# A fused cross-attention and expert kernel: first steps reordered with warming products, rank products one step later, keys spread behind VectorE's normalisation

## The chip, the cores and the metric

One core of one Trainium2 chip. The metric is the device time of the whole program in microseconds (us), the median of three runs. One more execution was recorded by the hardware profiler; all rows shown here come from that one.

## The reference, cut to what matters

The kernel computes one gated cross-attention layer and one gated mixture-of-experts layer over 2048 tokens (32 sequences of 64) of width 128, all in float32:

```python
x = x + tanh(g_xattn) * attention(layernorm(x), ctx, ctx, mask)   # 16 heads of 8
x = x + tanh(g_ffn) * experts(layernorm(x))                        # 8 experts, each token goes to one
...
scores = Q @ K^T / sqrt(8); scores[mask == 0] = -1e9; attn = softmax(scores); out = (attn @ V) @ w_o + b_o
...
logits = (x @ w_red) @ (wg / max(norm(wg), 1e-4)).T
gates = softmax(logits); idx = argmax(gates); scores = gates[idx]
h = gelu(x @ w1[idx] + b1[idx]); out = (h @ w2[idx] + b2[idx]) * scores
```

## The kernel before, in words

The 2048 tokens are 16 tiles of 128 rows, two sequences to a tile. Every engine has its own hand-written instruction stream, and semaphores order the streams against each other; within a stream everything runs in the order written. The order of the attention half comes from one loop over steps, `attention_steps`, with `base` from -4 to 16. In each step every engine works on several tiles at different stages: `step.tile(k)` is tile `base + k`, or nothing where there is no such tile. I write "step 8" for base 8.

The stages of one tile t, with the engine and the line of each:

- VectorE takes the statistics of its rows (L818, L823), GpSimd (POOL in the profile) turns the variance into a reciprocal root with two short operations (L404, L408), and VectorE writes the normalised rows `xn_sb` (L854). All three happen in step t - 3.
- TensorE transposes `xn_sb` (L1019), ScalarE (ACT) copies the result to `xT` (L526), and TensorE projects queries, keys and values (L998, L999, L1001) in step t - 2. ScalarE copies these out with their biases (`kT` L542, `qT` L543, `v_st` L566).
- GpSimd spreads the keys of the tile over four heads into `k_st` (L417) in step t - 1. For this it waits only for the copies of ScalarE and for the scores of tile t - 2, whose buffer it takes.
- In step t TensorE writes the mask into the scores' banks (L1067) and adds the scores in two halves (L1080); between the halves it does the transpose of `xn_sb` of tile t + 2. VectorE takes the row maxima (L829) and subtracts them (L835), ScalarE takes the exponential (L554).
- In step t + 1 TensorE transposes the probabilities (L1090), ScalarE copies them (`probsT` L534), and TensorE weighs the values (L1126) and sums the probabilities (L1133).
- In steps t + 2 and t + 3 follow VectorE's reciprocal (L806) and product (L699), the output projection (L1023), the bias added by GpSimd (`add_bias`, L440) and the residual (L705). In step t + 3 VectorE normalises the new rows (`x2n`, L719), in step t + 4 TensorE transposes them (L1027) and finds the eight logits (L1031).

Tiles are gated in groups: tiles 0 to 3, 4 to 7, 8 and 9, 10, 11, 12 and 13, 14, 15. When the last tile of a group has its logits, in step last + 5, VectorE finds the top logit (L727, L731), a one-hot of the chosen expert (L737 to L747), and TensorE counts how many tokens chose each expert before this one (`find_ranks`, L1042 to L1046), at the end of that same step, behind `find_logits` (L1031). In the step after it VectorE turns the ranks into a row number (`place`, L751 to L780), and GpSimd scatters the finished rows to DRAM by that number (L456). `SCATTERS` says in which steps: two tiles each in steps 10, 11, 14, 15 and 16, one in front of GpSimd's powers and one behind them.

After the attention the experts run: rows are loaded back from DRAM, 23 chunks of 128 rows go through two products (L1197, L1218), and GpSimd scatters the results to the output (L495). The change does not touch this half.

Around the first steps: TensorE's stream does in step 0 first the transpose and projection of tile 2, then `setup()` (four products for the gate and the attention's bias, L968 to L973), and only then the scores of tile 0. `keep_warm` (L984) issues products whose result nobody reads. VectorE's setup functions run at the ends of steps -3 to 1. The SyncE queue (SP) loads the inputs: `load_gates` in step -2 and `load_rest` (the bias b2 and the rows of tiles 4 to 15, `x_all[:, 4:NT]`, L321) in step -1, each behind `load_columns` (the context of a tile, L341), which waits for a projection. ScalarE's queue clears the rows in DRAM in four transfers in steps 0 to 3 (L577).

The end of TensorE's step, where logits and ranks stand:

```python
if tx:
    if g:
        pe.wait_ge(logits_read, g.n + 1)
    ...
    find_logits(tx)
if g:
    find_ranks(g)
```

Of the kernel before, what the change touches and what calls it, by code (L numbers as in the profile page):

```python
# [32 lines left out]
P = 128  # L33
# [45 lines left out]
def flamingo_block(nc, x, ctx_T, mask, gates_x_ffn, w_q, w_k, w_v, qkv_b, w_o, b_o, w_red, wg, w1_b1, w2, b2, out):  # L79
# [35 lines left out]
    with ExitStack() as stack:  # L115
# [53 lines left out]
        stats1, stats2 = sb("stats1", [P, 6]), sb("stats2", [P, 6])  # L169
        mv1 = sb("mv1", [P, 2])  # L170
        veps1, veps2 = sb("veps1", [P, 1]), sb("veps2", [P, 2])
        rstd1 = sb("rstd1", [P, 1])
# [101 lines left out]
        WARM_AT_END, WARM_BEHIND_SCORES, WARM_FOR_PROJECTIONS, WARM_IN_DRAIN, WARM_BEFORE_EXPERTS = {-2: 4, -1: 4, 0: 4}, 4, 4, 10, 80  # L274
        LD_QKV, LD_GATE, LD_EXPERTS, CONSTS = 3 * 16, 3 * 16, NT * 16, 5
        FILLS = {0: (0, 6), 1: (6, 11), 2: (11, 16), 3: (16, FILL_PIECES)}
# [37 lines left out]
        def _(sp):  # L314
# [3 lines left out]
            def load_rest():  # L318

                sp.dma_start(b2_all[:], b2.rearrange("(o e) d -> o (e d)", o=1).to_broadcast([P, E * D])).then_inc(ld_bias, 16)  # L320
                sp.dma_start(x_all[:, 4:NT, :], xt[:, 4:NT, :]).then_inc(ld_x[2], 16)  # L321

# [3 lines left out]
            sp.dma_start(x_all[:, 2:4, :], xt[:, 2:4, :]).then_inc(ld_x[1], 16)  # L326
            sp.dma_start(wo_sb[:], w_o).then_inc(ld_wo, 16)
            sp.dma_start(bo_row[:], b_o.rearrange("(o d) -> o d", o=1)).then_inc(ld_wo, 16)

            def load_gates():  # L330
                sp.dma_start(wg_sb[:], wg).then_inc(ld_gate, 16)
                sp.dma_start(gates[:], gates_x_ffn.rearrange("(o n) -> o n", o=1).to_broadcast([P, 2])).then_inc(ld_gate, 16)
                sp.dma_start(wred_sb[:], w_red).then_inc(ld_gate, 16)
# [9 lines left out]
            def attention(step):  # L343
# [11 lines left out]
                if step.base == -2:  # L355
                    load_gates()
                if step.base == -1:
                    load_rest()
# [20 lines left out]
        def _(pool):  # L379
# [21 lines left out]
            def layer_norm_power(t, variance, veps, rstd, mv_done, veps_done, rstd_done, rstd_read):  # L401
# [4 lines left out]
                if t.follows(1) and rstd_read:  # L406
                    pool.wait_ge(rstd_read, t.n)
# [52 lines left out]
            def attention(step):  # L460
                first, second = SCATTERS.get(step.base, (None, None))
                t = step.tile(1)
                if t:
                    spread_keys(t)
# [8 lines left out]
                t = step.tile(3)  # L473
                if t:
                    layer_norm_power(t, mv1[:, 1:2], veps1[:], rstd1[:], mv1_done, veps1_done, rstd1_done, xn_done)
# [136 lines left out]
        def _(dve):  # L612
# [16 lines left out]
            def setup_projections():  # L629
                by_head = "p (d f g) -> p g f d"  # L630
# [170 lines left out]
            def attention(step):  # L801
# [11 lines left out]
                if t1:  # L813
                    if not t1.follows(1):
                        dve.wait_ge(ld_x[0], 16)
                    elif t1.n in (2, 4):
                        dve.wait_ge(ld_x[t1.n // 2], 16)
# [146 lines left out]
        def _(pe):  # L964
# [86 lines left out]
            def attention(step):  # L1051
# [101 lines left out]
                if g:  # L1153
                    find_ranks(g)
# [119 lines left out]
```

## Time and profile before

| | us |
|---|---|
| median of three runs | 183.98 (183.81 to 184.01) |
| the profiled execution | 183.82 |
| its span, first to last instruction | 182.1 |
| around the span in that execution | 1.72 |

How to read it: the profiled execution is 0.16 us under the median. Engines are PE (TensorE products), PEld (its weight loads), DVE (VectorE), ACT (ScalarE), POOL (GpSimd) and SP (SyncE). In a row of the timeline the columns are start, duration, engine, line, operation, output and inputs with their shapes, the count of merged instructions, and in brackets the idle time of that engine before it with what ended it. A group of several products is shown with the pipeline's end, so it looks longer than the time from its start to the next product.

### The profile page before, as it was taken

How to read it: one execution, taken by the hardware profiler on the slowest of the kernel's cores; microseconds unless marked ns; L12 is line 12 of the kernel's file. 1: busy time of each engine (PE TensorE's matmuls, PEld its weight loads, DVE VectorE, ACT ScalarE, POOL GpSimd, SP SyncE). 2: the span in 40 equal slices, each digit the busy share in tenths (PEclk: the TensorE clock that was granted, in tenths of full speed). 3: DMA queues.
4: the chain of work that ended last, by engine and by line, in shares of the span. 5: the costliest groups of instructions: out<-in, count | busy, mean ns of one | idle time of the engine just before them, and what ended most of it. 6: DMA issues, size and time to landing. Idle time of an engine off the chain costs nothing.

```text
span 182.1 us, 5731 instructions
## 1 busy us (share of the span) xinstructions
PE 154.4 (85%) x1959; PEld 121.9 (67%) x1959; DVE 134.2 (74%) x463; ACT 99.2 (54%) x319; POOL 89.2 (49%) x155
## 2 busy tenths in 40 slices
PE   0478889999999979979989897677699999999960
PEld 0455437767776747638657665566599999999960
DVE  6532549999999999998988889987425576766620
ACT  2051147877777777647728534141176766675730
POOL 4342513465555546678523844765024544554552
PEclk9999999999999999988988999999999999999996
DMA  3119365899222221132700001011403222120000
GB/s 105 47 23 246 122 243 137 279 297 314 86 58 76 72 78 40 60 96 61 253 11 2 33 16 34 30 35 47 116 9 88 61 76 74 52 63 27 22 10 0
DMA packets 15374, 15.91 MB, mean 87 GB/s; under 512 B 2395, under 2 KB 12640, under 8 KB 15346
## 3 DMA queue, kind: packets, MB, share of 16 engines
q1 hardware_dynamic: 10914, 8.51, 17.1%
q10 hardware_dynamic: 3184, 4.90, 8.0%
q0 software_dynamic: 1248, 2.14, 3.6%
q8 instruction: 16, 0.26, 0.6%
q14 instruction: 12, 0.10, 0.3%
HBM read 8.71 MB, written 7.30 MB: 88 GB/s over the span
## 4 chain that ended last, share of the span: by engine, by line
PE 45%; DVE 23%; issue 14%; POOL 4%; DMA 2%; ACT 1%; POOLq 1%; DVEq 1%; ACTq 0%
PE ps_PT L1218 9%; PE ps_S L1080 8%; PE ps_T L1197 6%; PE ps_PT L1090 5%; PE ps_QKV L1197 5%; DVE under_max L835 5%; DVE row_max L829 4%; DVE recip L806 3%; PE ps_O L1133 2%; PE ps_S L1067 2%; DVE xn_sb L854 2%; POOL out_dram L495 2%; PE ps_O L1126 2%; POOL token_rows L456 1%; PE ps_QKV L998 1%
## 5 line engine op out<-in xcount | busy, mean ns | idle before, releaser
L495 POOL DMA_INDIRECT out_dram<-res,idx x23 | 22.5, 976 | 30.1 <-DVE idx L929 26.9
L534 ACT COPY probsT<-ps_PT 128x512 f32<-128x512 f32 x32 | 17.5, 588 | 20.7 <-PE ps_PT L1090 19.7
L829 DVE TENSOR_REDUCE row_max<-ps_S 128x8 f32<-128x512 f32 x32 | 20.3, 677 | 6.2 <-PE ps_S L1080 6.2
L1218 PE MATMUL ps_PT<-w_sb,hidT 128*128 (+1 forms) x184 | 24.3, 276 | 0.0
L1080 PE MATMUL ps_S<-k_st,qT 32*64 32x256 f32 x256 | 23.7, 443 | 0.3
L417 POOL TENSOR_TENSOR k_st<-kT,own_head 128x512 f32<-128x512 f32 x16 | 16.7, 1042 | 14.6 <-ACT qT L543 14.0
L1218 PEld LDWEIGHTS ps_PT<-w_sb,hidT 128*128 128x128 f32 x184 | 22.3, 192 | 0.1
L835 DVE TENSOR_TENSOR under_max<-ps_S,row_max 128x512 f32<-128x512 f32 x32 | 20.5, 681 | 0.0
L554 ACT ACTIVATE probs<-under_max 128x512 f32<-128x512 f32 x32 | 19.2, 633 | 2.0 <-DVE under_max L835 1.6
L1090 PEld LDWEIGHTS ps_PT<-ident,probs 128*128 128x128 f32 x128 | 15.8, 156 | 6.7 <-issue 6.7
L1090 PE MATMUL ps_PT<-ident,probs 128*128 128x128 f32 x128 | 20.1, 307 | 0.0
L456 POOL DMA_INDIRECT token_rows<-x_all,slot x16 | 16.4, 1025 | 6.2 <-issue 5.0
L594 ACT COPY tokT<-ps_S 128x128 f32<-128x128 f32 x23 | 6.1, 266 | 20.8 <-PE ps_S L1205 20.8
L955 DVE SCALAR_TENSOR_TENSOR res<-ps_PT,tok 128x128 f32<-128x128 f32 x23 | 8.1, 350 | 11.1 <-PE ps_PT L1218 10.6
L806 DVE RECIPROCAL recip<-ps_O 128x128 f32<-128x128 f32 x15 | 14.2, 949 | 2.3 <-PE ps_O L1133 2.3
L404 POOL TENSOR_SCALAR veps<-x_all 128x1 f32<-128x1 f32 x16 | 3.1, 191 | 21.3 <-DVE x_all L713 21.0
L939 DVE COPY w_now<-w_sb 128x516 f32 x15 | 7.1, 472 | 7.8 <-issue 7.8
L566 ACT COPY v_st<-ps_QKV 64x64 f32<-64x64 f32 x60 | 12.2, 204 | 1.1
L1080 PEld LDWEIGHTS ps_S<-k_st,qT 32*64 32x64 f32 x256 | 7.1, 140 | 7.7 <-issue 2.7
L984 PE MATMUL ps_PT<-before_bf,ident_bf 128*128 128x128 bf16 x146 | 10.9, 229 | 1.3 <-issue 1.3
L542 ACT ACTIVATE kT<-ps_QKV,qk_bias 128x128 f32<-128x128 f32 x16 | 5.9, 368 | 10.8 <-issue 6.4
L1126 PE MATMUL ps_O<-probsT,v_st 128*32 128x64 f32 x512 | 10.5, 222 | 0.7 <-ACT probsT L534 0.5
(179 smaller groups left out, 358.5 us busy)
## 6 DMA issues: line engine op xcount, KB each, us to landing
token_rows<-zeros ACTq DMA_DIRECT2D x3, 1092.5 KB, 7.1
w_sb<-in_w_b_dram SPq DMA_DIRECT2D x8, 258.0 KB, 3.8
w_sb<-in_w_dram SPq DMA_DIRECT2D x8, 256.0 KB, 3.6
tok<-token_rows SPq DMA_DIRECT2D x23, 66.5 KB, 1.8
token_rows<-zeros ACTq DMA_DIRECT2D x1, 1311.0 KB, 6.3
cT<-in_ctx_T_dram SPq DMA_DIRECT2D x16, 64.0 KB, 2.2
x_all<-in_x_dram SPq DMA_DIRECT2D x1, 768.0 KB, 7.1
b_all<-in_b_dram SPq DMA_DIRECT2D x1, 512.0 KB, 5.1
```

The lines of the kernel that those rows point to most:

```text
L417: nc.gpsimd.tensor_tensor(k_st[t.of(2)][:].rearrange("p (b h k) -> p b h k", b=BT, h=HG), kT[t.of(2)][:].rearrange("p (b k) -> p b k", b=B ...
L456: nc.gpsimd.indirect_dma_start(rows_dram, bass.IndirectOffsetOnAxis(ap=slot[:, t.n:t.n + 1], axis=0), row_column(t, 0, ROW), None, bounds_ ...
L495: nc.gpsimd.indirect_dma_start(out_rows, bass.IndirectOffsetOnAxis(ap=idx[:, j.n:j.n + 1], axis=0), res[j.of(4)][:], None, bounds_check=TO ...
L534: nc.scalar.copy(probsT[:, cols], ps_PT[:, cols]).then_inc(PT_read, 1)
L554: nc.scalar.activation(probs[:, cols], under_max[:, cols], ACT.Exp).then_inc(probs_ready, 1)
L806: nc.vector.reciprocal(recip[:], ps_O[:, P:2 * P]).then_inc(recip_done, 1)
L829: nc.vector.reduce_max(row_max[:, half * HP:half * HP + HP], ps_S[:, half * 512:half * 512 + 512].rearrange("p (h k) -> p h k", k=S), AX_X ...
L835: nc.vector.tensor_tensor(under_max[:, half * 512:half * 512 + 512].rearrange("p (h k) -> p h k", k=S), ps_S[:, half * 512:half * 512 + 51 ...
L1080: ins = nc.tensor.matmul(ps_S[b * S:b * S + S, first:first + HG * S], qT[t.of(2)][rows, b * S:b * S + S], k_st[t.of(2)][rows, b * HG * S:( ...
L1090: ins = nc.tensor.transpose(ps_PT[:, r * P:r * P + P], probs[:, r * P:r * P + P], ident[:])
L1197: ins = nc.tensor.matmul(ps_H[j.of(2)][:, cols], w1_of(j)[:, cols], tokT[j.of(2)][:], start=True, stop=True)
L1218: ins = nc.tensor.matmul(ps_Y[j.of(2)], hidT[j.of(2)][:, c * P:c * P + P], w2_sb[:, bass.ds(e, 1), c, :].rearrange("p o d -> p (o d)"), st ...
```

## The change

Of the parts, in the order of the diff:

- Statistics and reciprocal root of tile t are taken in step t - 4 instead of t - 3, in two sets of buffers; the normalised rows are still written in step t - 3.
- Warming products: 18 at TensorE's start, 3 behind each transpose in steps before 0, 8 instead of 4 at the end of step 0; the 4 behind the first scores go.
- The clearing of the rows is cut into seven transfers of three pieces, in steps 1 to 7, instead of four transfers in steps 0 to 3.
- SP issues the loads of the gate, of w_o and of `x_all[:, 4:NT]` at its start, without a wait; b2 goes to step 8.
- GpSimd spreads the keys of tile t + 1 in step t only when VectorE has written the normalised rows of tile t + 2, which it does at the end of its step t - 1; this holds where t + 2 is a tile and t is at least 1.
- VectorE's `setup_order` comes a step before the other projections' setup, and `setup_output` goes from the end of step -1 to the end of step 0.
- TensorE's step 0 starts with the scores of tile 0; the transpose of tile 2 stands between their halves as in all other steps, its projection and `setup()` behind them. `setup_rest` goes to step 1.
- `find_ranks` of a group moves from the end of its step to the middle of the next one, behind the projection; for the fifth group, behind the loop.

```diff
-        WARM_AT_END, WARM_BEHIND_SCORES, WARM_FOR_PROJECTIONS, WARM_IN_DRAIN, WARM_BEFORE_EXPERTS = {-2: 4, -1: 4, 0: 4}, 4, 4, 10, 80
+        WARM_AT_FIRST, WARM_FOR_COPY, WARM_AT_END, WARM_FOR_PROJECTIONS, WARM_IN_DRAIN, WARM_BEFORE_EXPERTS = 18, 3, {-2: 4, -1: 4, 0: 8}, 4, 10, 80
         LD_QKV, LD_GATE, LD_EXPERTS, CONSTS = 3 * 16, 3 * 16, NT * 16, 5
-        FILLS = {0: (0, 6), 1: (6, 11), 2: (11, 16), 3: (16, FILL_PIECES)}
+        FILLS = {step: (3 * step - 3, 3 * step) for step in range(1, FILL_PIECES // 3 + 1)}
         ps_H = [ps_T, ps_QKV]
...
-            def load_rest():
-
-                sp.dma_start(b2_all[:], b2.rearrange("(o e) d -> o (e d)", o=1).to_broadcast([P, E * D])).then_inc(ld_bias, 16)
-                sp.dma_start(x_all[:, 4:NT, :], xt[:, 4:NT, :]).then_inc(ld_x[2], 16)
-
             sp.dma_start(cT[1][:], ctx_T[1]).then_inc(ld_c[1], 16)
             for half in range(2):
                 sp.dma_start(mask_sb[half * S:half * S + S], mask).then_inc(ld_mask, 16)
             sp.dma_start(x_all[:, 2:4, :], xt[:, 2:4, :]).then_inc(ld_x[1], 16)
+            sp.dma_start(wg_sb[:], wg).then_inc(ld_gate, 16)
+            sp.dma_start(gates[:], gates_x_ffn.rearrange("(o n) -> o n", o=1).to_broadcast([P, 2])).then_inc(ld_gate, 16)
+            sp.dma_start(wred_sb[:], w_red).then_inc(ld_gate, 16)
             sp.dma_start(wo_sb[:], w_o).then_inc(ld_wo, 16)
             sp.dma_start(bo_row[:], b_o.rearrange("(o d) -> o d", o=1)).then_inc(ld_wo, 16)
-
-            def load_gates():
-                sp.dma_start(wg_sb[:], wg).then_inc(ld_gate, 16)
-                sp.dma_start(gates[:], gates_x_ffn.rearrange("(o n) -> o n", o=1).to_broadcast([P, 2])).then_inc(ld_gate, 16)
-                sp.dma_start(wred_sb[:], w_red).then_inc(ld_gate, 16)
+            sp.dma_start(x_all[:, 4:NT, :], xt[:, 4:NT, :]).then_inc(ld_x[2], 16)
 
             def load_columns(step):
                 t = step.tile(4)
@@ -352,10 +346,8 @@
                     else:
                         sp.dma_start(w2_sb[:, e].rearrange("p c d -> p (c d)"),
...
-                if step.base == -2:
-                    load_gates()
-                if step.base == -1:
-                    load_rest()
+                if step.base == 8:
+                    sp.dma_start(b2_all[:], b2.rearrange("(o e) d -> o (e d)", o=1).to_broadcast([P, E * D])).then_inc(ld_bias, 16)
 
...
-                if t.follows(1) and rstd_read:
-                    pool.wait_ge(rstd_read, t.n)
+                if t.follows(2) and rstd_read:
+                    pool.wait_ge(rstd_read, t.n - 1)
...
                 if t:
+                    if t.follows(2) and step.tile(2):
+                        pool.wait_ge(xn_done, t.n + 2)
...
-                t = step.tile(3)
-                if t:
-                    layer_norm_power(t, mv1[:, 1:2], veps1[:], rstd1[:], mv1_done, veps1_done, rstd1_done, xn_done)
+                t = step.tile(4)
+                if t:
+                    own = slice(t.of(2), t.of(2) + 1)
+                    layer_norm_power(t, mv1[t.of(2)][:, 1:2], veps1[:, own], rstd1[:, own], mv1_done, veps1_done, rstd1_done, xn_done)
...
+            def setup_order():
                 dve.wait_ge(ident_ready, 1)
                 nc.vector.tensor_copy(by_head_cols[:].rearrange("p (g f d) -> p g f d", g=NG, f=HG),
                                       ident[:].rearrange(by_head, g=NG, f=HG)).then_inc(order_ready, 1)
+
+            def setup_projections():
                 dve.wait_ge(ld_qkv, LD_QKV)
                 nc.vector.tensor_scalar(wq_s[:].rearrange("p (g f d) -> p g f d", g=NG, f=HG), wq_sb[:].rearrange(by_head, g=NG, f=HG),
...
+                if tn:
+                    if not tn.follows(1):
                         dve.wait_ge(ld_x[0], 16)
-                    elif t1.n in (2, 4):
-                        dve.wait_ge(ld_x[t1.n // 2], 16)
-                    nc.vector.bn_stats(stats1[:], x_all[:, bass.ds(t1.n, 1), :].rearrange("p o d -> p (o d)")).then_inc(stats1_done, 1)
+                    elif tn.n in (2, 4):
+                        dve.wait_ge(ld_x[tn.n // 2], 16)
+                    nc.vector.bn_stats(stats1[tn.of(2)][:], x_all[:, bass.ds(tn.n, 1), :].rearrange("p o d -> p (o d)")).then_inc(stats1_done, 1)
                 if t2:
                     row_mean(t2)
-                if t1:
-                    dve.wait_ge(stats1_done, t1.n + 1)
-                    nc.vector.bn_aggr(mv1[:], stats1[:]).then_inc(mv1_done, 1)
+                if tn:
+                    dve.wait_ge(stats1_done, tn.n + 1)
+                    if tn.follows(2):
+                        dve.wait_ge(xn_done, tn.n - 1)
+                    nc.vector.bn_aggr(mv1[tn.of(2)][:], stats1[tn.of(2)][:]).then_inc(mv1_done, 1)
 
                 t = step.tile(0)
                 if t:
...
+                if step.base == -4:
+                    setup_order()
                 if step.base == -3:
                     setup_projections()
                 if step.base == -2:
                     setup_mask()
                 if step.base == -1:
                     setup_gate()
+                if step.base == 0:
                     setup_output()
                 if step.base == 1:
                     setup_routing()
...
+            pe.wait_ge(consts, CONSTS)
+            keep_warm(WARM_AT_FIRST)
...
-                first_scores = step.base == 0
-                if first_scores or not step.tile(0):
+                if not step.tile(0):
                     transpose_x(step)
-                if first_scores:
-                    project(step)
-                    setup()
+                    if step.tile(2):
+                        keep_warm(WARM_FOR_COPY)
                 t = step.tile(0)
                 if t:
...
-                            if not first_scores:
-                                transpose_x(step)
+                            transpose_x(step)
                             pe.wait_ge(S_half, t.n + 1)
...
-                if first_scores:
-                    setup_rest()
-                    keep_warm(WARM_BEHIND_SCORES)
-                elif step.tile(2):
+                if step.tile(2):
                     project(step)
+                    if step.base == 0:
+                        setup()
+                    if step.base == 1:
+                        setup_rest()
                 elif step.tile(0):
 
                     pe.wait_ge(v_read, 4 * NT)
                     keep_warm(WARM_FOR_PROJECTIONS, ps_QKV)
+                if completes(step.tile(-6)):
+                    find_ranks(completes(step.tile(-6)))
                 to, tx = step.tile(-2), step.tile(-4)
...
-                if g:
-                    find_ranks(g)
                 if step.base in WARM_AT_END:
                     keep_warm(WARM_AT_END[step.base])
 
             attention_steps.run(attention)
+            find_ranks(GROUPS[4])
```

## Rows read from the trace of the kernel before

**Rows 1.** Profile page: span; shares of the last chain; one load (KB, us).

```profile
span 182.1 us, 5731 instructions
...
PE 45%; DVE 23%; issue 14%; POOL 4%; DMA 2%; ACT 1%; POOLq 1%; DVEq 1%; ACTq 0%
...
x_all<-in_x_dram SPq DMA_DIRECT2D x1, 768.0 KB, 7.1
```

**Rows 2.** Windows, mask product to mask product: length, busy by engine, PEclk, DMA.

```profile
35.06:60.52 25.46, 25.30 (x432) 17.76 (x429) 25.46 (x65) 20.10 (x61) 15.11 (x31) 1.00 0.53 159
60.52:67.13 6.61, 5.47 (x92) 3.81 (x92) 6.54 (x21) 5.33 (x18) 3.53 (x8) 1.00 0.34 90
67.13:77.73 10.60, 10.32 (x176) 7.25 (x172) 10.25 (x33) 6.60 (x20) 6.15 (x12) 1.00 0.17 48
77.73:85.74 8.01, 6.79 (x88) 4.84 (x88) 7.18 (x16) 4.31 (x13) 6.42 (x10) 0.79 0.23 68
85.74:92.35 6.61, 5.47 (x92) 3.81 (x92) 6.37 (x19) 5.05 (x18) 3.55 (x8) 1.00 0.64 198
92.35:99.08 6.73, 6.73 (x90) 5.03 (x87) 5.09 (x19) 3.00 (x8) 1.60 (x3) 0.75 0.01 2
99.08:104.93 5.85, 4.98 (x87) 3.27 (x88) 4.98 (x15) 3.56 (x11) 4.92 (x8) 1.00 0.08 27
```

**Rows 3.** Timeline of the first 23 us, rows of the first steps.

```profile
6.01 0.35 DVE L854 TENSOR_SCALAR xn_sb<-x_all,mv,rstd 128x128 f32<-128x128 f32 x1 [0.97 <-POOL rstd L408]
...
9.81 1.04 POOL L417 TENSOR_TENSOR k_st<-kT,own_head 128x512 f32<-128x512 f32 x1 [0.63 <-ACT qT L543]
...
12.30 0.63 PE L984 MATMUL ps_PT<-before_bf,ident_bf 128*128 128x128 bf16 x4
...
13.38 0.43 SPq L321 DMA_DIRECT2D x_all<-in_x_dram  x1
...
14.52 0.79 PE L998 MATMUL ps_QKV<-xT,wq_scaled 128*128 128x128 f32 x2 [1.37 <-ACT xT L526]
...
17.86 0.61 PE L1067 MATMUL ps_S<-mask_bf,token_of_row 64*128 64x512 bf16 x2
...
20.82 1.29 DVE L829 TENSOR_REDUCE row_max<-ps_S 128x8 f32<-128x512 f32 x2 [1.82 <-PE ps_S L1080]
```

**Rows 4.** The chain that ended last, steps 1 and 4 (start, us, what).

```profile
23.36 0.61 PE ps_S L1067 x2
...
26.49 1.90 PE ps_PT L1090 x8
...
41.84 1.02 PE ps_PT L1090 x8
```

**Rows 5.** Timeline of step 7, and of one unhindered L854.

```profile
57.90 1.07 ACT L534 COPY probsT<-ps_PT 128x512 f32<-128x512 f32 x2 [0.97 <-PE ps_PT L1090]
...
58.97 1.28 DVE L835 TENSOR_TENSOR under_max<-ps_S,row_max 128x512 f32<-128x512 f32 x2
...
60.16 0.61 DVE L719 TENSOR_SCALAR x2n<-x_all 128x128 f32<-128x128 f32 x1
...
60.52 0.39 PE L1067 MATMUL ps_S<-mask_bf,token_of_row 64*128 64x512 bf16 x2
...
73.13 0.33 DVE L854 TENSOR_SCALAR xn_sb<-x_all,mv,rstd 128x128 f32<-128x128 f32 x1
```

**Rows 6.** Timeline, end of step 8, where the first group is gated.

```profile
66.06 0.39 PE L1031 MATMUL ps_T<-wgate,x2T 128*128 128x8 f32 x2 [0.66 <-DVE under_top L731]
...
66.92 0.19 PE L1042 MATMUL ps_T<-onehot,before_bf 128*128 128x32 bf16 x1 [0.47 <-DVE onehot L747]
```

**Rows 7.** Timeline, steps 10 to 11: scatter, normalisation, transpose.

```profile
77.25 1.04 POOL L456 DMA_INDIRECT token_rows<-x_all,slot  x1 [0.25 <-issue]
...
77.56 1.91 DVE L719 TENSOR_SCALAR x2n<-x_all 128x128 f32<-128x128 f32 x1
...
79.93 0.33 PE L1019 MATMUL ps_T<-ident,xn_sb 128*128 128x128 f32 x1 [1.22 <-DVE xn_sb L854]
```

More of the change, by code:

```diff
@@ L168, in flamingo_block @@
         cT = [sb(f"cT{i}", [D, P]) for i in range(2)]
[L169 to L172, printed above, removed]
+        stats1, stats2 = [sb(f"stats1_{i}", [P, 6]) for i in range(2)], sb("stats2", [P, 6])
+        mv1 = [sb(f"mv1_{i}", [P, 2]) for i in range(2)]
+        veps1, veps2 = sb("veps1", [P, 2]), sb("veps2", [P, 2])
+        rstd1 = sb("rstd1", [P, 2])
         xn_sb = sb("xn_sb", [P, D])
@@ L627, in setup_values @@
                 dve.sem_inc(v_clear, 1)
-            def setup_projections():
-                by_head = "p (d f g) -> p g f d"
+            by_head = "p (d f g) -> p g f d"
+            def setup_order():
                 dve.wait_ge(ident_ready, 1)
@@ L801, in attention @@
             def attention(step):
-                t, t2, t1 = step.tile(-2), step.tile(-3), step.tile(3)
+                t, t2, t1, tn = step.tile(-2), step.tile(-3), step.tile(3), step.tile(4)
                 if t:
@@ L812, in attention @@
                     row_stats(t2)
-                if t1:
-                    if not t1.follows(1):
+                if tn:
+                    if not tn.follows(1):
                         dve.wait_ge(ld_x[0], 16)
-                    elif t1.n in (2, 4):
-                        dve.wait_ge(ld_x[t1.n // 2], 16)
-                    nc.vector.bn_stats(stats1[:], x_all[:, bass.ds(t1.n, 1), :].rearrange("p o d -> p (o d)")).then_inc(stats1_done, 1)
+                    elif tn.n in (2, 4):
+                        dve.wait_ge(ld_x[tn.n // 2], 16)
+                    nc.vector.bn_stats(stats1[tn.of(2)][:], x_all[:, bass.ds(tn.n, 1), :].rearrange("p o d -> p (o d)")).then_inc(stats1_done, 1)
                 if t2:
                     row_mean(t2)
-                if t1:
-                    dve.wait_ge(stats1_done, t1.n + 1)
-                    nc.vector.bn_aggr(mv1[:], stats1[:]).then_inc(mv1_done, 1)
+                if tn:
[3 more added lines that the diff above has]
+                    nc.vector.bn_aggr(mv1[tn.of(2)][:], stats1[tn.of(2)][:]).then_inc(mv1_done, 1)
                 t = step.tile(0)
@@ L854, in attention @@
                     nc.vector.tensor_scalar(xn_sb[:], x_all[:, bass.ds(t1.n, 1), :].rearrange("p o d -> p (o d)"),
-                                            mv1[:, 0:1], rstd1[:, 0:1], ALU.subtract, ALU.mult).then_inc(xn_done, 1)
+                                            mv1[t1.of(2)][:, 0:1], rstd1[:, t1.of(2):t1.of(2) + 1], ALU.subtract, ALU.mult).then_inc(xn_done, 1)
                 if g:
```

## The prediction

> **What bounds the kernel now.** I read the page first, for the span and the chain that ended last: 182.1 us, with TensorE 45% of the chain and VectorE 23% [rows 1]. No single engine carries the time, so the change has to be priced step by step. I then cut the attention half into windows from one mask product to the next [rows 2]. The reader should see three kinds of step there.
>
> - Steps 3 to 7 take 25.46 us together, 5.1 each, with TensorE and VectorE both busy almost all the time.
> - Step 8 takes 6.61, and steps 11 to 14 take 8.01, 6.61, 6.73 and 5.85; these are the steps in which a group is gated, or that follow a scatter.
> - The first mask product comes only at 17.86 and the fourth at 35.06 [rows 2, 3].
>
> Third, I asked who waits in each kind, in the timelines and the chain.
>
> *First steps.* The keys of tile 0 are spread at 9.81 + 1.04 = 10.85, and TensorE's four warming products of step -1 end at 12.30 + 0.63 = 12.93. The mask of tile 0 still starts at 17.86, because tile 2's projection (from 14.52, after 1.37 of idling) and `setup()` stand in front of it [rows 3]. The engine is also slow here. The PEclk column reads 1.00 for these stretches, but eight transposes take 1.90 in step 1 and 1.02 in step 4 [rows 4]: the clock is at its lower level, 1.2 GHz, and later at 2.4. It rose after TensorE had run from 23.36 on without a gap that the chain shows.
>
> *Steady steps.* In step 7 ScalarE's copies end at 57.90 + 1.07 = 58.97, TensorE then weighs values and finds logits, and its next mask starts at 60.52. VectorE released that mask at 58.97 + 1.28 = 60.25, 0.27 earlier [rows 5]. So the loop TensorE, ScalarE, TensorE sets 5.13, and VectorE is not what is waited for, though it looks fully busy: its two normalisations are stretched, 0.61 for x2n against 0.33 for an unhindered one of the same shape [rows 5].
>
> *Gating steps.* At the end of step 8 TensorE idles 0.66 for VectorE's logits, then 0.47 for the one-hot that the ranks need; all of it delays the next mask [rows 6]. Between steps 10 and 11, x2n starts at 77.56 and ends at 79.47, held first by a scatter (until 78.29) and then for about the length of one spread of keys, 1.04. Tile 13's transpose starts late, behind 1.22 of idling [rows 7], and the clock then falls: 0.79 on average in that step and 0.75 in step 13 [rows 2].
>
> **The change, part by part.**
>
> *Scores of tile 0 first.* The mask now follows the warming products directly. Earlier work moves little: tile 0's rows wait for GpSimd's power as before (6.01, after 0.97 [rows 3]); the order copy leaves their path, worth up to 0.5; GpSimd's powers of tile 1 now come just then and could hold them by up to 0.8. I take 12.6 for the mask, within 12.4 to 13.4. The 18 first products lie in front of 6.36, when tile 0's rows are normalised and TensorE has nothing else; the 3 behind each transpose lie under ScalarE's copy. Scores with their transpose take 26.49 - 23.36 = 3.13 at the lower level [rows 4]; scaled by 1.02/1.90 that is about 1.7, with the last result's way 1.8 (an estimate). From row maximum to next mask VectorE needs 23.36 - 20.82 = 2.54 [rows 3, 4].
>
> - Clock up by then: row maximum at 14.4, mask 1 at 16.9. In between TensorE has tile 2's projection and `setup()`, 17.86 - 14.52 = 3.34 at the lower level, so 1.8, and eight warming products, at most 0.7: they just fit. I put mask 1 at 17.0, row maximum 1 at 18.8. The rest of TensorE's step is 5.13 - 1.8 = 3.3, so mask 2 at 22.1 (VectorE would allow 21.3) and mask 3 at most 5.13 later, 27.2. Against 35.06: **-7.9**.
> - Clock still down: row maximum 0 at 15.7, then 3.34 and the eight products (0.9): mask 1 at 20.0 against 23.36, -3.4. The rest lies between that, if the clock rises at the same place in the work, and 0, if step 1's remaining 3.3 runs at half speed. I take -2.4.
>
> I take the first. The new order leaves TensorE with short gaps between about 3 and 12 us, where the old one had 1.37 in front of tile 2's projection; but whether that raises the clock no row can show.
>
> *Loads.* SP issues the gate's three loads, w_o's two and x_all[4:] without waiting, so the last goes out near 7 instead of 13.38 [rows 3]; tile 4's statistics now stand in front of tile 0's row maximum and wait for it. It is 768 KB, and took 7.1 us to land [rows 1]: about 14.0 at worst, level with the row maximum, so nothing to 0.5. The context loads of tiles 2 and 3 queue behind it but are wanted only past 14. b2 is wanted by the experts alone; in step 8 it adds one issue between weight loads. ScalarE issues seven clears instead of four, each some 0.4 us on its queue if it is like SP's 0.43 [rows 3], one a step, in steps where it idles 0.97 before its copies [rows 5]; the last must land before step 10's scatter, three steps away. All at nothing; if ScalarE lacked that idling, three times 0.4.
>
> *Earlier statistics* move two VectorE and two GpSimd instructions a step forward by one tile; their count stays. The power is then never late; in the steady steps it was not.
>
> *Keys spread behind VectorE.* In a steady step GpSimd's spread moves about 1.1 later, out of VectorE's two normalisations. Behind its new wait stand add_bias, the powers and the scatters; add_bias and keys are wanted a step later, the powers about 2 us later. VectorE gains some 0.4 a step, but TensorE's loop stays at 5.13 [rows 5], so steps 3 to 7: 0. The Trainium skill, SBUF — State Buffer, "SBUF: two separate sides", says that VectorE and GpSimd share a port pair which whoever starts first holds for the whole instruction, the loser blocking fully. The held x2n agrees with it [rows 7].
>
> *Ranks one step later.* In step 8 the two idles 0.66 and 0.47 and the products' 0.2 stand in front of the next mask [rows 6]. The second and third go; of the first some 0.2 stays, since x2n is no longer held: 6.61 becomes 5.3, **-1.3**. The same in step 12: **-1.3**. In step 14, with a small group, half a microsecond: **-0.5**. The ranks return as 0.1 to 0.2 in the next step, where ScalarE's copies hide part. Steps 9 and 10 (10.60 together): 0, the later ranks against a shorter x2n. Step 11: 8.01 becomes 5.13 if nothing is held, 6.4 if the second scatter (1.04 plus its 0.25 of issue) holds a normalisation, as it still can; with the transpose on time the clock does not fall. I take 5.8, **-2.2**. Step 13: 6.73 was slow by clock, now 5.13 plus `place` on VectorE, 5.6: **-1.1**.
>
> Sum: -7.9 - 1.3 - 2.2 - 1.3 - 1.1 - 0.5 = -14.3. The profiled execution took 183.82, which gives 169.5; the median stands 0.16 higher, so **169.7**.
>
> **Rivals.**
>
> 1. *The clock stays down through the first steps.* For it: warming products did not raise it before. Against: the gaps are shorter now. -2.4 instead of -7.9: 175.2.
> 2. *The scatter steps keep their time.* The second scatters of steps 10 and 11 still stand next to the normalisations; if they hold them and the clock falls twice as now, steps 11 and 13 gain nothing and step 12 only half: 14.3 - 2.2 - 1.1 - 0.7 = 10.3, so 173.7, and with rival 1 179.2.
> 3. *VectorE's hold was what set the steady steps.* Then each of four gives back 0.4: 168.1. Against it stand the 0.27 in [rows 5]. The skill's port rule above, taken alone, says so: the blocked time would come back in full.
> 4. *Slower.* The place is TensorE's clock behind step 1. At the lower level a step costs up to 5.13 x 1.90/1.02 = 9.5, 4.4 more. The old order got its rise from an unbroken run of scores, transposes and projection; if the new one, with `setup()` between, breaks it, rival 1's gain plus the gating's, 8.8, is gone after two more such steps. It decides if tile 4's mask still runs at the lower level; with three such steps 188.
> 5. *It does not do what it says*: x_all[4:] lands so late that the first row maximum waits; within 0.2% only if all else fails too.
>
> **How the numbers follow.** Chances: forecast 0.45, rival 1 0.28, rival 2 0.14, rival 3 0.06, rival 4 0.05, rival 5 0.02. The forecast's own range is 167.5 to 172; with rivals 1, 2 and 3 the range is 167.0 to 178.5, leaving out rivals 4 and 5 and the worst of rival 2. A measurement of this kernel can tell about 0.2%. Faster: 0.45 + 0.28 + 0.14 + 0.06 = 0.93; same 0.02; slower 0.05.
>
> **What would show it.** Right: the first mask near 12.6 and the fourth near 27; L1090 at about 1.0 for eight in step 1; masks 5.1 apart in steps 4 to 7 although x2n and L854 last 0.33; no idling in front of L1042; step 11 under 6.4 with PEclk 1.00. Wrong: L1090 at 1.9 in step 1 (rival 1), PEclk under 1 between steps 10 and 14 (rival 2), steady steps under 5.0 (rival 3), L1090 at 1.9 behind tile 4's mask (rival 4).

## The result, and the profile after

The changed kernel takes **170.46 us** (median of ten executions, 168.79 to 176.33) against 184.04 (183.81 to 186.66) for the kernel before: 0.916 of its time, with a 95% interval of 0.910 to 0.921 (a ratio of the undisturbed, shorter executions on both sides; the medians give 0.926). The forecast was 169.7 and rival 1 stood at 175.2. Both are in these ten: five executions lie between 168.79 and 169.31, four between 174.62 and 176.33, one at 171.60. In the two that were profiled, what parts them is when TensorE's clock comes up, and the first profile (174.61) is a late one. A second profiled execution of the unchanged kernel (`after_again`, 168.98) is an early one; it stands with the experiments, but its rows are used from here on.

The page of the changed kernel: span, shares of the last chain, and the load of the later tiles.

```profile
span 172.9 us, 5795 instructions
...
PE 51%; DVE 18%; issue 13%; POOL 9%; DMA 2%; ACT 2%; POOLq 1%; DVEq 0%; ACTq 0%
...
x_all<-in_x_dram SPq DMA_DIRECT2D x1, 768.0 KB, 5.0
```

The windows from mask product to mask product: step 1, then steps 3 to 7 together and then one row a step (columns as in [rows 2]).

```profile
19.64:27.42 7.78, 7.78 (x84) 5.16 (x83) 3.78 (x17) 2.87 (x7) 1.43 (x3) 1.00 0.06 19
...
32.53:57.74 25.21, 25.21 (x427) 17.76 (x428) 24.52 (x67) 19.46 (x61) 14.86 (x31) 1.00 0.62 200
57.74:62.95 5.21, 5.20 (x87) 3.62 (x87) 5.02 (x16) 3.93 (x13) 2.83 (x7) 1.00 0.64 203
62.95:68.66 5.71, 5.41 (x94) 3.82 (x93) 5.66 (x19) 4.28 (x14) 2.89 (x6) 1.00 0.56 169
68.66:73.81 5.15, 5.15 (x89) 3.62 (x88) 5.15 (x18) 3.66 (x13) 3.69 (x7) 1.00 0.18 56
73.81:79.35 5.54, 5.38 (x87) 3.63 (x87) 4.75 (x14) 4.57 (x15) 4.92 (x8) 1.00 0.34 87
79.35:84.66 5.31, 5.20 (x87) 3.63 (x88) 5.25 (x16) 3.64 (x12) 3.97 (x8) 1.00 0.76 261
84.66:90.17 5.51, 5.41 (x93) 3.83 (x93) 5.43 (x16) 4.18 (x14) 3.40 (x6) 1.00 0.01 3
90.17:95.86 5.69, 5.10 (x85) 3.27 (x85) 5.59 (x19) 3.49 (x11) 3.92 (x7) 1.00 0.09 27
```

Against [rows 2]: step 8 is 5.21 where it was 6.61, step 11 is 5.54 where it was 8.01, and PEclk no longer falls below 1.00 in steps 11 and 13. Steps 3 to 7 are as long as before, within 0.25, although TensorE is now busy in all of their 25.21. Step 9 alone is longer: 5.71. (Before, steps 9 and 10 together took 10.60, in two parts of 5.13 and 5.47.)

The timeline of the same execution: masks, transposes, and the instructions around the moved spread.

```profile
12.26 0.61 PE L1070 MATMUL ps_S<-mask_bf,token_of_row 64*128 64x512 bf16 x2
...
22.70 1.97 PE L1092 MATMUL ps_PT<-ident,probs 128*128 128x128 f32 x8
...
51.78 0.34 DVE L717 TENSOR_SCALAR x2n<-x_all 128x128 f32<-128x128 f32 x1
...
62.91 1.04 POOL L409 TENSOR_TENSOR k_st<-kT,own_head 128x512 f32<-128x512 f32 x1 [1.76 <-DVE xn_sb L854]
...
63.19 0.81 DVE L745 TENSOR_TENSOR onehot<-gate_key,key_top 128x32 bf16<-128x32 f32 x1
...
66.31 0.18 PE L1047 MATMUL ps_T<-onehot,before_bf 128*128 128x32 bf16 x1
...
79.22 0.35 DVE L717 TENSOR_SCALAR x2n<-x_all 128x128 f32<-128x128 f32 x1 [0.79 <-POOL x_all L400]
```

Three things are to be seen. The mask of tile 0 starts 5.6 earlier than in [rows 3], but the eight transposes of step 1 still last 1.97: here the clock is at its lower level (1.2 GHz) as in [rows 4], though PEclk reads 1.00 in that window and TensorE is busy in all of its 7.78. x2n lasts 0.34, not the 0.61 of [rows 5]: the spread no longer holds it. And the spread now holds something else: it starts at 62.91, and the one-hot, which lasts 0.19 where nothing holds it (run e3), takes 0.81.

### The profile page after: what moved, and what is told of

It reads as the page before. It is cut to its first block, busy times and chain, and to the rows that moved or that the text cites. A ratio compares the mean times of both kernels' runs of the same rounds, so it can differ in the third digit from the quotient of the medians.

```text
span 172.9 us, 5795 instructions
## 1 busy us (share of the span) xinstructions
PE 154.3 (89%) x1983; PEld 122.0 (71%) x1983; DVE 130.7 (76%) x463; ACT 98.3 (57%) x319; POOL 89.6 (52%) x155
## 4 chain that ended last, share of the span: by engine, by line
PE 51%; DVE 18%; issue 13%; POOL 9%; DMA 2%; ACT 2%; POOLq 1%; DVEq 0%; ACTq 0%
PE ps_PT L1222 9%; PE ps_S L1082 7%; PE ps_T L1201 6%; PE ps_PT L1092 5%; PE ps_QKV L1201 5%; POOL token_rows L448 4%; DVE under_max L835 2%; PE ps_QKV L1001 2%; DVE recip L804 2%; PE ps_O L1131 2%; PE ps_S L1070 2%; DVE row_max L829 2%; POOL out_dram L490 2%; PE ps_T L1024 2%; PE ps_QKV L1002 2%
## 5 line engine op out<-in xcount | busy, mean ns | idle before, releaser
L409 POOL TENSOR_TENSOR k_st<-kT,own_head 128x512 f32<-128x512 f32 x16 | 16.7, 1044 | 25.1 <-DVE xn_sb L854 16.9
L1082 PE MATMUL ps_S<-k_st,qT 32*64 32x256 f32 x256 | 23.0, 432 | 0.2
L1092 PEld LDWEIGHTS ps_PT<-ident,probs 128*128 128x128 f32 x128 | 14.5, 146 | 6.1 <-issue 6.1
L1092 PE MATMUL ps_PT<-ident,probs 128*128 128x128 f32 x128 | 18.3, 289 | 0.0
L987 PE MATMUL ps_PT<-before_bf,ident_bf 128*128 128x128 bf16 x170 | 14.0, 241 | 4.4 <-POOL before_bf L390 3.1
L958 DVE SCALAR_TENSOR_TENSOR res<-ps_PT,tok 128x128 f32<-128x128 f32 x23 | 8.1, 351 | 11.0 <-PE ps_PT L1222 10.5
L987 PEld LDWEIGHTS ps_PT<-before_bf,ident_bf 128*128 128x128 bf16 x170 | 12.4, 111 | 5.2 <-POOL before_bf L390 3.1
L804 DVE RECIPROCAL recip<-ps_O 128x128 f32<-128x128 f32 x15 | 14.3, 951 | 0.2
L1138 PE MATMUL ps_O<-probsT,ones_st 128*32 128x128 f32 x256 | 10.8, 273 | 0.4 <-issue 0.4
L1131 PE MATMUL ps_O<-probsT,v_st 128*32 128x64 f32 x512 | 10.5, 222 | 0.4 <-ACT probsT L529 0.3
```

Of the source, the lines that this page charges most:

```text
L804: nc.vector.reciprocal(recip[:], ps_O[:, P:2 * P]).then_inc(recip_done, 1)
L987: nc.tensor.matmul(bank[:, 0:P], ident_bf[:], before_bf[:], start=True, stop=True)
L1082: ins = nc.tensor.matmul(ps_S[b * S:b * S + S, first:first + HG * S], qT[t.of(2)][rows, b * S:b * S + S], k_st[t.of(2)][rows, b * HG * S:( ...
L1092: ins = nc.tensor.transpose(ps_PT[:, r * P:r * P + P], probs[:, r * P:r * P + P], ident[:])
```

## Experiments

e1 to e4 ran on one chip (where the kernel before took 183.72 to 186.41, median 185.21), the other four on another (183.35 to 186.47, median 183.84). The theory behind all of them: the first steps gain twice, by their order and by a clock that comes up early because TensorE's gaps are closed; the late ranks carry steps 8 and 12, the spread's wait carries step 11.

### after_again: the changed kernel once more

No edit.

> The changed kernel once more, for an execution in which TensorE's clock comes up early, and for its times on the same chip as the next three. Theory: times lie about 169 and about 175; in one of about 169 the eight transposes of step 1 last 1.0 to 1.1 and mask 3 comes 5 to 6 us earlier than 32.5, at 26 to 27.5; in one of about 175 it comes at 32.5. Rival: the two groups differ behind step 3 (the gating steps, the drain or the experts), and mask 3 stands at 32.5 in both.

Measured: 171.09 (168.98 to 174.66, six executions); the profiled one took 168.98. Its windows of the first steps, of steps 3 to 7 and of all behind the last mask, and then its timeline:

```profile
11.69:16.13 4.44, 4.37 (x41) 2.52 (x39) 3.43 (x10) 2.93 (x12) 2.41 (x10) 1.00 0.12 33
16.13:20.92 4.79, 4.79 (x83) 3.33 (x83) 4.12 (x15) 3.89 (x13) 1.86 (x4) 1.00 0.27 64
20.92:26.83 5.91, 4.78 (x87) 3.27 (x84) 5.73 (x22) 3.72 (x12) 2.14 (x4) 1.00 0.71 206
26.83:52.04 25.21, 25.21 (x427) 17.76 (x428) 24.52 (x67) 19.46 (x61) 14.86 (x31) 1.00 0.63 194
...
90.14:167.20 77.06, 64.30 (x695) 59.62 (x694) 48.65 (x215) 37.36 (x133) 36.18 (x43) 0.98 0.17 45
```

```profile
10.84 0.48 PE L1002 MATMUL ps_QKV<-cT,wk_by_head 128*128 128x128 f32 x2
11.15 0.39 PE L1004 MATMUL ps_QKV<-wv_sb,cT 128*128 128x128 f32 x2
...
17.90 1.09 PE L1092 MATMUL ps_PT<-ident,probs 128*128 128x128 f32 x8
...
20.85 1.05 POOL L409 TENSOR_TENSOR k_st<-kT,own_head 128x512 f32<-128x512 f32 x1 [2.48 <-DVE xn_sb L854]
...
20.91 1.01 DVE L679 CAST iota_j<-iota_j_int 1x15 f32<-1x15 int32 x1
...
26.83 0.39 PE L1070 MATMUL ps_S<-mask_bf,token_of_row 64*128 64x512 bf16 x2 [1.14 <-DVE under_max L835]
...
115.06 0.30 PE L1209 MATMUL ps_S<-ident,tok_n 128*128 128x128 f32 x1 [0.89 <-DVE tok_n L930]
```

The clock rose near 11 (the same pair of products takes 0.63 at the lower level, then 0.48, then 0.39), the eight transposes of step 1 last 1.09, and mask 3 comes at 26.83. In the profile above it came at 32.53, 5.70 later; the spans differ by 172.9 - 167.2 = 5.7. So these two executions differ there and nowhere else. Up to 10.84 TensorE's rows in the two profiles agree within 0.03 us, and from 10.25 on neither shows it idle before the clock is up, near 11 here and behind 26 there: the gaps alone do not settle when it rises. The second thing to see is step 2, 5.91: VectorE still has the setup of the routing to do at the end of its step 1, one cast of it is held by the spread for 1.01, and the mask waits 1.14 for VectorE. This is not the moved spread's doing alone: in e3, where the spread is at its old place, step 2 is 5.85.

### e1_no_warming: without the new products

```
-        WARM_AT_FIRST, WARM_FOR_COPY, WARM_AT_END, ... = 18, 3, {-2: 4, -1: 4, 0: 8}, ...
+        WARM_AT_FIRST, WARM_FOR_COPY, WARM_AT_END, ... = 0, 0, {-2: 4, -1: 4, 0: 4}, ...
```

> The changed kernel without its new warming products: none ahead of the first projection, none behind the transposes of x, four instead of eight behind tile 0. Theory: the executions of the changed kernel that took about 169 us are those in which TensorE's clock came up before tile 1's scores, and these products, with the gaps that they close, are what brings it up. Then no execution gets it: all take 174 to 176.5, the eight transposes of step 1 last 1.9, and the mask of tile 1 comes at 19 to 20, that of tile 3 at 32 to 33. Rival: the moment at which the clock rises has nothing to do with the warming products; then the times lie about 169 and about 175 as they did with them, median near 170.5.

Measured: 174.64 (174.24 to 176.34, four executions), mask 1 at 19.20, mask 3 at 32.09:

```profile
19.20 0.61 PE L1070 MATMUL ps_S<-mask_bf,token_of_row 64*128 64x512 bf16 x2
...
22.27 1.97 PE L1092 MATMUL ps_PT<-ident,probs 128*128 128x128 f32 x8
```

No execution came near 169, while of the sixteen timed with the products eight took 170.5 or less. On this chip e3 and e4, which have the products, had the clock up early in their profiles. So the products, idle work in themselves, seem to be what can bring the clock up early; four executions are few, and e5, which adds products alone, bears it out. Where they don't, they cost a little: mask 1 stood at 19.64 with them.

### e2_ranks_own_step: the ranks back where they were

```
-                if completes(step.tile(-6)):
-                    find_ranks(completes(step.tile(-6)))
...
                     find_logits(tx)
+                if g:
+                    find_ranks(g)
```

> The changed kernel with a group's rank products back at the end of the step that gates it. Theory: the late ranks carry steps 8 and 12, and the spread's wait carries step 11; so step 8 goes from 5.2 to about 6.2 and step 12 from 5.3 to about 6.3, step 14 gains 0.3 back, step 9 loses its extra 0.5: 2 us in all, 171 where the changed kernel takes 169. Rival: it is the unheld normalisations that shorten steps 8 to 13 and the ranks were hidden anyway: within 0.5 us of the changed kernel, step 8 under 5.6.

Measured: 179.26 (173.65 to 179.57). The profiled execution (179.13) had the clock down in the first steps, as that of the page above, so these two are compared. Windows and timeline of e2:

```profile
57.72:64.24 6.52, 5.47 (x93) 3.81 (x93) 6.28 (x19) 5.04 (x18) 4.13 (x8) 1.00 0.64 217
64.24:69.36 5.12, 5.12 (x90) 3.62 (x87) 4.77 (x19) 2.88 (x8) 1.57 (x5) 1.00 0.29 94
...
79.77:86.39 6.62, 5.48 (x92) 3.81 (x92) 6.52 (x19) 4.88 (x18) 5.28 (x9) 1.00 0.64 207
86.39:93.10 6.71, 6.71 (x90) 5.04 (x87) 5.07 (x19) 3.56 (x10) 2.29 (x5) 0.75 0.00 1
```

```profile
64.03 0.19 PE L1047 MATMUL ps_T<-onehot,before_bf 128*128 128x32 bf16 x1 [1.03 <-DVE onehot L745]
...
86.18 0.19 PE L1047 MATMUL ps_T<-onehot,before_bf 128*128 128x32 bf16 x1 [1.03 <-DVE onehot L745]
```

Step 8 is back at 6.52, step 12 at 6.62, and step 13 at 6.71 because the clock fell behind the second of these waits (PEclk 0.75). The one-hot is held by the moved spread here too (0.81), so that TensorE waits 1.03 for it and not the 0.47 of [rows 6]. Step 9 is 5.12 again. Steps 8 to 14 take 98.70 - 57.72 = 40.98 against 95.86 - 57.74 = 38.12: the late ranks are worth 2.9 there, where 2 was expected. The other 1.7 of this execution lies behind mask 15 (78.70 against 77.04), nearly all of it behind the first rows of the experts (54.25 against 52.74), and is no part of the ranks' place.

### e3_no_spread_wait: without GpSimd's new wait

```
-                    if t.follows(2) and step.tile(2):
-                        pool.wait_ge(xn_done, t.n + 2)
                     spread_keys(t)
```

> The changed kernel without GpSimd's wait ahead of the spread of keys. Theory: steps 3 to 7 stay at 5.1 each, because TensorE's loop sets them, with x2n or the normalised x stretched to 0.6 again; steps 10 to 13 grow by 1 to 3 us together, since the spread and a scatter hold the normalisations there, and the one-hot of steps 8 and 12 is short again (0.2 instead of 0.8): 170 to 172 where the changed kernel takes 169. Rival 1: the wait gives nothing, since the earlier statistics and late ranks do it all: within 0.4, or faster by 0.4 to 0.8 through the one-hots and step 2's setup that are no longer held. Rival 2: VectorE's hold does set the steady steps: 0.4 more in each of steps 3 to 7, 2 us more besides.

Measured: 177.47 (172.57 to 179.91); the profiled one (172.57) had the clock up early, so it is set beside after_again. Windows and timeline of e3:

```profile
26.45:51.91 25.46, 25.28 (x428) 17.76 (x429) 25.46 (x65) 19.95 (x61) 14.02 (x29) 1.00 0.60 193
...
68.36:76.39 8.03, 6.82 (x88) 4.89 (x88) 7.17 (x16) 4.30 (x13) 6.41 (x10) 0.79 0.21 68
```

```profile
67.88 1.04 POOL L448 DMA_INDIRECT token_rows<-x_all,slot  x1 [0.26 <-issue]
...
68.20 1.90 DVE L715 TENSOR_SCALAR x2n<-x_all 128x128 f32<-128x128 f32 x1
68.95 1.05 POOL L409 TENSOR_TENSOR k_st<-kT,own_head 128x512 f32<-128x512 f32 x1
...
70.56 0.33 PE L1022 MATMUL ps_T<-ident,xn_sb 128*128 128x128 f32 x1 [1.22 <-DVE xn_sb L852]
```

This is [rows 7] over again, scatter, spread, x2n of 1.90 and 1.22 of idling, and with it the 8.03 and the 0.79 of step 11. From mask 3 to mask 15 the run needs 66.74 where after_again needs 63.31; step 11 makes 2.5 of these 3.4, and steps 8 and 12, both 5.86, make 0.65 and 0.54, while step 9 is 0.37 shorter (5.33). Step 2 is 5.85, though the spread is back at its old place: there it holds the normalised x of step 1 (1.08 from 20.11), with the routing's setup behind it. The steady steps are 25.46 and so no more than 0.25 longer in five: rival 3 of the prediction is out. The other three executions, 175.50 to 179.91, were not profiled.

### e4_gaps_filled: TensorE's last gaps ahead of the scores closed

```
+            keep_warm(6)
             def transpose_x(step):
...
-                        keep_warm(WARM_FOR_COPY)
+                        keep_warm(WARM_FOR_COPY if step.base < -1 else 7)
```

> The changed kernel with the two idle stretches that TensorE still has in its first 12 us filled by warming products: six behind the bias product (0.57 idle there) and seven instead of three behind tile 1's transpose (0.40). Theory (the clock comes up where TensorE runs without a gap): every execution then takes 168.5 to 169.5, with eight transposes of step 1 at 1.0, mask 1 near 17 and mask 3 near 27. Rival: the moment of the rise is not set by these gaps: two groups of times remain, about 169 and about 175.

Measured: 173.48 (171.86 to 174.59), the profiled one 172.49. The first half of the theory held there: mask 1 at 15.31, mask 3 at 26.00, mask 15 at 89.31 (after_again: 90.14). The time did not follow; from mask 15 to the end it is 81.39, where it was 77.06. Its timeline at the first expert:

```profile
115.08 0.35 DVE L930 TENSOR_SCALAR tok_n<-tok 128x128 f32<-128x128 f32 x1 [4.12 <-DMA tok<-token_rows]
...
115.57 0.30 PE L1211 MATMUL ps_S<-ident,tok_n 128*128 128x128 f32 x1 [2.19 <-DVE tok_n L930]
116.23 2.08 PE L1203 MATMUL ps_T<-tokT,w_sb 128*128 128x128 f32 x8 [0.35 <-ACT tokT L589]
```

SP issued the first rows at 111.76 and VectorE had them at 115.08, 3.3 later; in after_again it was 2.0. TensorE idled 2.19 instead of 0.89, and the clock fell: eight products 2.08, where they take 1.16. That is 4.3 given back behind the attention, where the first rows came late, and not in the first steps. Whether two groups of times remain, four executions cannot tell; of the twelve of e6 and e7, which start in the same way, none took more than 170.44.

### e5_before_warmed: the order before, with warming products

```
+            pe.wait_ge(consts, CONSTS)
+            keep_warm(30)
             pe.wait_ge(order_ready, 1)
...
                     transpose_x(step)
+                    if step.tile(2):
+                        keep_warm({-2: 4, -1: 7, 0: 12}[step.base])
...
-                    keep_warm(WARM_BEHIND_SCORES)
+                    keep_warm(18)
```

> The kernel before with nothing changed but warming products: 30 ahead of the bias product, 4, 7 and 12 behind the transposes of the first three tiles, 18 instead of 4 behind the scores of tile 0, where TensorE idled or waited. Theory (clock and order are two gains): the clock comes up early here too and brings mask 3 from 35.06 to 29 to 30.5, 5 of the 7.9; the order alone is worth the 2.5 that the changed kernel had at the lower level; the time is 178 to 179.5, steps 8 to 14 as before. Rival 1: the clock needs the new order: mask 3 within 1 us of 35, time within 1 of 184. Rival 2: the order carries nearly all: mask 3 at 33 or later though the transposes of step 1 last 1.0.

Measured: 180.23 (179.16 to 181.67, six executions), 0.980 of the time before (0.976 to 0.984). Mask 3 came at 31.73. In the timeline the clock is up at 8.05, falls again behind the wait for tile 1's rows, and is back by 14.84:

```profile
8.05 0.39 PE L999 MATMUL ps_QKV<-cT,wk_by_head 128*128 128x128 f32 x2
...
10.35 0.35 PE L1021 MATMUL ps_T<-ident,xn_sb 128*128 128x128 f32 x1 [1.47 <-DVE xn_sb L854]
...
11.77 0.63 PE L999 MATMUL ps_QKV<-cT,wk_by_head 128*128 128x128 f32 x2
```

The window of its step 2:

```profile
25.79:31.73 5.94, 4.77 (x89) 3.26 (x85) 5.76 (x24) 3.80 (x13) 3.17 (x6) 1.00 1.07 263
```

So the parts of the first steps can be told apart by where mask 3 starts, in one profiled execution each:

| | clock late | clock early | the clock's gain |
|---|---|---|---|
| order before | 35.06 | 31.73 | 3.33 |
| new order | 32.53 | 26.83 | 5.70 |
| the order's gain | 2.53 | 4.90 | 8.23 together |

Neither rival holds: the clock can be had without the order, and the order is worth 2.5 without it (3.0 without the new products, 32.09 in e1) and up to 4.9 with it; the 4.9 holds what the fall between 10.5 and 14.8 cost e5. The expected 29 to 30.5 for mask 3 was missed, by that fall and by a step 2 of 5.94, and with it the expected time of 178 to 179.5. Steps 8 to 14 took 43.73 against 44.41, but not step by step as before: step 11 was 5.12 and step 12 7.92.

### e6_setup_and_onehot_ahead: VectorE's two groups out of the spread's way

On top of e4:

```
+                if step.base == 1:
+                    setup_routing()
                 if t1:
                     dve.wait_ge(rstd1_done, t1.n + 1)
...
-                if step.base == 1:
-                    setup_routing()
...
                         pool.wait_ge(xn_done, t.n + 2)
+                    if completes(step.tile(-6)):
+                        pool.wait_ge(onehot_done, completes(step.tile(-6)).n + 1)
```

> The changed kernel with the idle stretches filled as in the run before, and with two of VectorE's groups taken out of the moved spread: the routing's setup stands ahead of the normalisation of x in step 1, and the spread of steps 9 and 13 waits for the one-hot too. Theory: mask 3 comes about 0.9 earlier than with the gaps filled alone (26.00), at 25.1; step 9 falls from 5.7 to 5.2, step 13 from 5.35 to 5.2; 1.3 to 1.6 in all, and what the experts' first rows give back stays as it falls. Rival: the setup delays the normalised x and so the spread that step 2 wants, and the later spread delays add_bias and the powers: within 0.4 of the time with the gaps filled alone, or slower.

Measured: 169.79 (167.22 to 170.44, six executions); the profiled one took 169.88. Windows and timeline of e6:

```profile
20.84:25.73 4.89, 4.77 (x89) 3.27 (x85) 4.75 (x15) 3.71 (x12) 2.19 (x4) 1.00 0.72 204
...
56.14:61.48 5.34, 5.34 (x93) 3.83 (x93) 5.29 (x21) 4.21 (x15) 2.94 (x6) 1.00 0.51 164
```

```profile
56.38 0.19 DVE L747 TENSOR_TENSOR onehot<-gate_key,key_top 128x32 bf16<-128x32 f32 x1
...
114.39 0.30 PE L1213 MATMUL ps_S<-ident,tok_n 128*128 128x128 f32 x1 [2.30 <-DVE tok_n L932]
...
116.67 2.08 PE L1205 MATMUL ps_QKV<-tokT,w_sb 128*128 128x128 f32 x8 [0.35 <-ACT tokT L591]
```

Step 2 is 4.89 where it was 5.89 in e4, step 9 is 5.34 where it was 5.70, the one-hot 0.19; steps 3 to 14 take 62.42 against 63.31 in after_again. Mask 3 itself came at 25.73, not 25.1, since the clock rose later than in e4's profile. The loss ahead of the experts is here too, with the same idling and the same 2.08.

### e7_longer_bridge: more products ahead of the experts

On top of e6, `WARM_BEFORE_EXPERTS` 112 instead of 80.

> As the kernel of e6, with 112 instead of 80 warming products ahead of the experts. Theory: with the gaps filled, the run lost 4.2 us again behind step 15, since the first rows landed 1.4 later than in the changed kernel's profile, TensorE idled 2.2 and the clock fell (eight products of the first expert at 2.08 instead of 1.16). 32 more products are 1.9 us: the idling falls under 1, the experts' first eight products last 1.2 in every profile, and the time is 1.5 to 3 below that of e6 wherever its clock fell, and up to 1.2 above it where the rows came in time. Rival: the clock falls there for another reason (it falls with the products too), and the time is 1 or more above that of e6.

Measured: **168.16** (167.58 to 169.18, six executions), 0.914 of the time before (0.911 to 0.918), where the changed kernel in the same runs had 0.923 (0.918 to 0.928).

```profile
114.61 0.30 PE L1213 MATMUL ps_S<-ident,tok_n 128*128 128x128 f32 x1 [0.16 <-DVE tok_n L932]
115.26 1.16 PE L1205 MATMUL ps_T<-tokT,w_sb 128*128 128x128 f32 x8 [0.35 <-ACT tokT L591]
```

The rows were as late as in e6 (3.1 from their issue), but TensorE idled 0.16 and the eight products took 1.16: it is the idling, not the late rows, that cost the clock. The mean granted clock says the same of the executions without a profile: 0.979 in five of e6's six and 0.995 in its shortest, 0.989 to 0.994 in all six of e7. The median is 1.6 below e6's; e6's lowest, 167.22, is below e7's, as expected where the rows come in time. Its median lies 2.9 below that of after_again, and its executions spread over 1.6 us, not 5.7: of the kernels run here it is the one to keep.

## Why the prediction came out as it did

The sum, term by term, with after_again beside it (the execution that the forecast was about); each is its window less that of before:

| term | predicted | measured |
|---|---|---|
| first steps (mask 3) | -7.9 | -8.23 |
| steps 3 to 7 | 0 | -0.25 |
| step 8 | -1.3 | -1.40 |
| steps 9 and 10 | 0 | +0.26 |
| step 11 | -2.2 | -2.49 |
| step 12 | -1.3 | -1.29 |
| step 13 | -1.1 | -1.22 |
| step 14 | -0.5 | -0.17 |
| behind mask 15 | 0 | -0.11 |
| sum | -14.3 | -14.9 |

- **First steps, and rival 1.** Both prices were near: 169.0 for a forecast of 169.7, 174.6 for rival 1's 175.2. What was not seen is that they are no alternatives. One program does either, from execution to execution, so the median falls between them. That it came out at 170.46, near the forecast, is luck: with four early executions in the ten instead of five it would have been about 173. "Whether that raises the clock no row can show" was so. e5 and e1 say that the products can bring it up early, after_again that they don't always suffice. The prediction's ground, shorter gaps, is not enough: the late profile ran from 10.25 to behind 26 without idling before its clock rose. What settles it within one program stays open.
- **Masks.** 12.6, 17.0, 22.1, 27.2 were predicted and 11.69, 16.13, 20.92, 26.83 came. The start was 0.9 earlier: 0.57 of it by the clock, which was up before the first scores (12.26 in the late profile), and 0.34 without it. Step 2 was 0.8 longer than the 5.1 allowed.
- **A failed step: step 2.** Mask 3 was put "at most 5.13 later" than mask 2, as in a steady step; it came 5.91 later, behind VectorE. The routing's setup at the end of VectorE's step 1 was left out of the sum. With the clock down, VectorE had more room for it (step 2 took 4.70 before and 5.11 in the late profile); with the clock up it had not. The spread makes it worse by holding one of VectorE's rows there, at the new place (1.01) as at the old one (e3 and e5: 1.08 for the normalised x, step 2 of 5.85 and 5.94), so the move did not cause it. In e6, where the setup stands ahead of the normalised x and nothing is held, step 2 is 4.89.
- **A failed step: the spread's new place.** Of that move I priced what waits behind it in GpSimd's queue and what VectorE gains by it, and not what VectorE runs at the new place. There stands the one-hot of steps 8 and 12. "Steps 9 and 10: 0, the later ranks against a shorter x2n" was wrong by that: step 9 grew by 0.57, and moving the spread behind the one-hot took 0.36 of it away (e6), as did the old place (e3). The Trainium skill, SBUF — State Buffer, "SBUF: two separate sides", says that a VectorE instruction with two inputs in SBUF waits for a GpSimd one that reads there and started first. The one-hot, 0.81 under the spread and 0.19 away from it, agrees.
- **Steady steps, and rival 3.** VectorE got its time back (x2n 0.34) and the steps stayed, for the reason given: TensorE's loop is the longer one. e3, where the holds are back, is 0.25 longer in five steps.
- **Ranks.** Steps 8 and 12 by the reason given, and no idling ahead of L1047; e2 puts 2.9 on the ranks' place, 1.2 of it in step 13. e3 gives the part of the unheld x2n, 0.65 and 0.54. Step 13 had another cause than the prediction's: it laid the low clock there to the late transpose of step 11. In e3 that transpose and the 0.79 of step 11 are back, and step 13 is 5.33 at 1.00; in e2, with the ranks in their own step, it is 6.71 at 0.75. So it was step 12's wait for the ranks' one-hot.
- **Step 11, and rival 2.** By the reason given (e3). The 5.52 that is left is another wait than the one I named: the second scatter holds no normalisation, but x2n waits 0.8 for GpSimd's power, which is queued behind that scatter.
- **Step 14** was over-rated by 0.3: in e2, with the ranks in their own step, it is 5.60, no longer than the 5.69 of the profile beside it, so their place is worth nothing there. What sets this step stays open.
- **Loads.** x_all[4:] was issued at 6.75, and in neither profile did tile 4's statistics wait for it; rival 5 is out. b2, the clears and the earlier statistics were not tried by themselves.
- **Rival 4** did not come: in after_again the clock, once up, stayed up through the attention.

Two executions of the changed kernel, at 171.6 and 171.7, fit neither group, and three of the long ones (174.66, 176.12, 176.33) are not like the late profile. The mean granted clock of these five is 0.940 to 0.977, where both profiles have 0.991 and 0.992, so all five lost clock somewhere behind the first steps. The loss ahead of the experts would explain that (0.970 in e4's profile), but none such was profiled, so it stays open.

## What to carry to other kernels

When an instruction is moved out of one engine's way, list what the other engine runs at the new place, and price each of these as held. When a step gets shorter, list what the other engines still have to do in it: the setup that cost nothing in step 1 set the next step as soon as the clock was up. Where a stage starts with dependent small steps, look at how long the same matmul takes in them and not at the mean clock alone: cheap products that close TensorE's gaps gave back 5.7 us of 175 here where the clock then rose early, and 32 more at the seam between two stages another 1.6. After a gain, follow the whole span to its end; e4 won in the first stage and lost 4.3 in the next one.

## What the runs showed of the hardware

- With the same program the clock rose near 11 us in one execution and behind 26 in another, and with the gaps closed at 7 (e4) or close to 11 (e6, e7). In the late one TensorE was busy in all of 12.26 to 27.42, and in the kernel before it rose behind 28, when TensorE had run since 23.36 without idling.
- The clock doesn't fall at the idling but some time behind it: in e6 TensorE idled 2.30 before 114.39, the next eight products still took 1.16, and those from 116.67 took 2.08. In e4 it idled 2.19, and the first eight behind it already took 2.08.
- PEclk read 1.00 in stretches in which eight transposes took 1.97 and not 1.09; only their length tells that the clock was at 1.2 GHz.
- The first rows of the experts took 1.9 to 2.0 from their issue to VectorE's start in seven profiles (before, both of the changed kernel, e1, e2, e3, e5) and 3.1 to 3.3 in three (e4, e6, e7). Why, the runs don't show.
